# Macaron layer on one core: expert blocks handled in packs of up to four, with indirect transfers issued a pack at a time

**Profile.** The page is one execution under the profiler, slowest core; times in us unless marked ns, Lnnn a source line. Parts: engine busy times, 40 slices in busy tenths (PEclk is TensorE's granted clock), DMA queues, the critical chain, the costliest instruction groups (busy, mean ns, idle before and its releaser), DMA issues.

```text
span 415.2 us, 6711 instructions
## 1 busy us (share of the span) xinstructions
PE 278.6 (67%) x1985; PEld 253.5 (61%) x1986; DVE 152.0 (37%) x675; ACT 143.9 (35%) x280; POOL 159.5 (38%) x187
## 2 busy tenths in 40 slices
PE   3226359981399359997376781599718998878650
PEld 2216359971299259985165551499618998878640
DVE  5691015710111013574169651557002221312234
ACT  4212125521154035653133241275114564434220
POOL 4447710067414720007702477001760006566650
PEclk9999559996589658999575787789856999889785
DMA  7913231122195210111100011112211222222115
GB/s 252 321 34 95 52 33 34 34 59 57 44 211 183 58 44 27 38 41 46 52 6 0 2 44 51 47 33 58 83 51 55 76 66 70 59 70 77 57 38 171
DMA packets 34254, 29.33 MB, mean 71 GB/s; under 512 B 4824, under 2 KB 29152, under 8 KB 34224
## 3 DMA queue, kind: packets, MB, share of 16 engines
q1 hardware_dynamic: 29312, 18.65, 15.0%
q0 software_dynamic: 4768, 9.78, 9.8%
q10 hardware_dynamic: 144, 0.52, 0.3%
HBM read 15.68 MB, written 13.26 MB: 70 GB/s over the span
## 4 chain that ended last, share of the span: by engine, by line
PE 51%; another core or an unknown queue 18%; issue 13%; DVE 10%; DMA 3%; ACT 2%; ACTq 1%; POOL 1%; SPq 0%; DVEq 0%; POOLq 0%
PE bank L1073 20%; PE bank L1085 18%; PE bank L1064 3%; PE bank L1143 2%; DVE xs L871 2%; PE bank L1030 2%; PE bank L1123 2%; PE bank L1014 2%; PE bank L1107 1%; PE bank L1133 1%; ACT w_block L567 1%; DVE xa L732 1%; DMA router_rows<-in_L_ffn_router_w 1%; DMA y_rows<-final_rows 1%
## 5 line engine op out<-in xcount | busy, mean ns | idle before, releaser
L1073 PE MATMUL bank<-xT,w_block 128*128 128x128 f32 x736 | 113.8, 300 | 37.8 <-issue 27.0
L1073 PEld LDWEIGHTS bank<-xT,w_block 128*128 128x128 f32 x736 | 102.8, 214 | 41.4 <-issue 36.5
L1085 PE MATMUL bank<-w_sb,act 128*128 x736 | 109.2, 296 | 19.5 <-issue 11.2
L1085 PEld LDWEIGHTS bank<-w_sb,act 128*128 128x128 f32 x736 | 100.0, 211 | 23.9 <-issue 23.9
L573 ACT ACTIVATE act<-bank 128x512 f32<-128x512 f32 x92 | 54.9, 597 | 157.8 <-PE bank L1073 72.1
L857 DVE COPY yb<-bank 128x128 f32<-128x128 f32 x92 | 26.6, 290 | 183.9 <-PE bank L1085 91.6
L500 POOL DMA_INDIRECT y_rows<-slots_out,slot_of x48 | 45.9, 957 | 64.9 <-DMA slots_out<-yb 50.9
L476 POOL DMA_INDIRECT xb_first<-xn_rows,row_in x46 | 43.6, 949 | 57.7 <-issue 42.9
L567 ACT COPY w_block<-w_sb 128x512 f32 x92 | 56.4, 613 | 20.7 <-issue 20.4
L511 POOL DMA_INDIRECT final_rows<-yb,row_of x23 | 22.4, 974 | 52.0 <-DVE row_of L847 38.2
L844 DVE COPY xT<-bank 128x128 f32<-128x128 f32 x92 | 26.1, 283 | 20.4 <-remote 13.4
(11 more groups left out here) (124 smaller groups left out, 243.5 us busy)
## 6 DMA issues: line engine op xcount, KB each, us to landing
slots_out<-yb SPq DMA_DIRECT2D x69, 64.0 KB
w_sb<-in_L_ffn_w SPq DMA_DIRECT2D x8, 512.0 KB, 7.4
xb_numbered<-numbered_slots SPq DMA_DIRECT2D x23, 64.5 KB
slots_in<-w_sb SPq DMA_DIRECT2D x4, 368.0 KB
xb_numbered<-slots_in SPq DMA_DIRECT2D x23, 64.0 KB
numbered_slots<-numbered SPq DMA_DIRECT2D x3, 387.0 KB
xs<-in_L_attn_x SPq DMA_DIRECT2D x4, 256.0 KB, 3.4
out<-xs SPq DMA_DIRECT2D x8, 128.0 KB
```

Of the source, the lines that this page charges most:

```text
L1073: mm = nc.tensor.matmul(h_ps[k][:, q * P:(q + 1) * P], w1_block[c2 % UNROLL][:, q * P:(q + 1) * P], xT[c2 % UNROLL][:], start=True, stop=True)
L1085: mm = nc.tensor.matmul(y_ps[k][:, 0:D], act[c3 % UNROLL][:, q * P:(q + 1) * P], w2_sb[:, bass.ds(at + q * D, D)], start=(q == 0), stop=(q ...
```

**Starting point.**

- median of three runs: 418.84 us (416.03 to 419.93)
- profiled execution: 416.92 us, span 415.2 us
- granted TensorE clock, mean: 0.818
- TensorE matmuls busy: 278.6 us (67%)
- first and second products: 113.8 and 109.2 us
- VectorE, ScalarE, GpSimd busy: 152.0, 143.9, 159.5 us
- indirect transfers on GpSimd: 149, each about 0.95 us of issuing

**Reference program.**

```python
def _L0_ffn_ref(x, router_w, w1, w2):          # D = 128, H = 512, E = 8 experts
    xf = x.reshape(-1, d)
    probs = jax.nn.softmax(xf @ router_w.T, axis=-1)
    topv, topi = jax.lax.top_k(probs, 2)
    topv = topv / (topv.sum(axis=-1, keepdims=True) + 1e-09)
    cw = (jax.nn.one_hot(topi, e, dtype=xf.dtype) * topv[..., None]).sum(axis=1)
    h = jax.nn.gelu(jnp.einsum('td,edh->teh', xf, w1), approximate=False)
    y = jnp.einsum('teh,ehd->ted', h, w2)
    return jnp.einsum('te,ted->td', cw, y).reshape(b, s, d)

x = x + 0.5 * _L0_ffn_ref(_layernorm(x), router_w, w1, w2)
x = x + _L0_attn_ref(_layernorm(x), Qw, Kw, Vw)     # causal softmax attention, one head
x = x + 0.5 * _L0_ffn_ref(_layernorm(x), router_w, w1, w2)
```

**Patch.** Blocks are grouped in packs: each phase has packs of 1, 2, ten times 4, 2 and 1 blocks. The turned rows of a pack share one PSUM bank and one copy to SBUF, and so do its results, in one of two banks; first products have four banks. Weights of a block and Gelu results have eight buffers in place of four, packs of rows and of results three. One transfer stores a pack's results, and in the second phase one loads a pack's rows. The gathers of a pack wait until the pack two before it has been turned; the return of the first group is split in four parts, which wait for products and lie between the gathers of the last packs; the scatter for the last group waits at two points for products; four of that group's returns come before its first final stores and three behind each pack's. The loops of the second phase are unrolled.

```diff
+PACK = 4
+PACK_SIZES = [1, 2] + [PACK] * 10 + [2, 1]
+H_BANKS = 4
+WIDE_BUFS = 8
+PACK_BUFS = 3
+FETCH_SEMS = 4
...
-        xT_ps, h_ps, y_ps = bank[0:2], bank[2:4], bank[4:6]
+        xT_ps, y_ps = bank[0], (bank[1], bank[4])
+        h_ps = (bank[2], bank[3], bank[5], bank[6])
...
+        FIRST_RETURN = 11
+        FIRST_RETURN_WAITS = (29, 33, 37, 41)
+        FETCHED_AMID = ((11,), (12, 13), (), ())
+        LAST_SCATTER_WAITS = {3: 12, 6: 15}
+        RETURNED_FIRST, RETURNED_BESIDE = 4, 3
...
+            def store(n):
+                k, size = n % PACK_BUFS, len(blocks_of(n))
+                sp.wait_ge(y_copied, n + 1)
+                there = slots_out[group_of_pack(n)][rows_of_pack(n), :].rearrange("(j p) d -> p j d", p=P)
+                sp.dma_start(there, yb_pack[k][:, 0:size, :]).then_inc(y_stored[k], 16)
...
-            def gather_in(g):
-                pool.wait_ge(xn_stored[g], 16)
-                pool.wait_ge(rows_known, g + 1)
-                for b in range(MAX_BLOCKS):
-                    c = g * MAX_BLOCKS + b
-                    if c >= UNROLL:
-                        pool.wait_ge(x_fetched[c % UNROLL], 16 * (c // UNROLL))
-                    if g:
-                        pool.wait_ge(xT_ready, b + 1)
+            def gather_in(n):
+
+                g = group_of_pack(n)
+                if n in (0, GROUP_PACKS):
+                    pool.wait_ge(xn_stored[g], 16)
+                    pool.wait_ge(rows_known, g + 1)
+                if n > 2:
+                    pool.wait_ge(xT_ready, n - 1)
+                for c in blocks_of(n):
+                    b = c % MAX_BLOCKS
                     pool.indirect_dma_start(
                         xb_first[:, b, :], None, xn_rows[g],
-                        bass.IndirectOffsetOnAxis(ap=row_in[g][:, b:b + 1], axis=0)).then_inc(x_fetched[c % UNROLL], 16)
+                        bass.IndirectOffsetOnAxis(ap=row_in[g][:, b:b + 1], axis=0)).then_inc(x_fetched[n % FETCH_SEMS], 16)
...
                 for t in range(GT):
+                    if r == 3 and t in LAST_SCATTER_WAITS:
+                        pool.wait_ge(h_ready, BLOCKS + LAST_SCATTER_WAITS[t])
                     for k in range(TOP):
...
             normalise_rows(0)
-            gather_in(0)
-            gather_in(1)
-            for p in range(GROUPS):
-                for _ in gather(p):
-                    pass
+            for n in range(FIRST_RETURN):
+                gather_in(n)
+            returning = gather(0)
+            for i in range(GT // 2):
+                pool.wait_ge(h_ready, FIRST_RETURN_WAITS[i])
+                some_of(returning, TOP * GT // 4)
+                for n in FETCHED_AMID[i]:
+                    gather_in(n)
+            for _ in chain(returning, gather(1)):
+                pass
...
             returning = gather(2)
-            assert len([b for b in range(MAX_BLOCKS) if b % FINAL_PACE]) >= TOP * GT
-            for b in range(MAX_BLOCKS):
-                store_final(b)
-                if b % FINAL_PACE:
-                    next(returning, None)
+            some_of(returning, RETURNED_FIRST)
+            for n in range(LAST_PACKS, 2 * PACKS):
+                store_final(n)
+                some_of(returning, RETURNED_BESIDE)
+            for _ in returning:
+                pass
...
+                def copy_y(n):
+                    columns = slice(0, len(blocks_of(n)) * D)
+                    before = n - PACK_BUFS
+                    dve.wait_ge(y_ready, n + 1)
+                    if before >= LAST_PACKS:
+                        dve.wait_ge(final_stored[n % PACK_BUFS], 16 * transfers_until(before, LAST_PACKS, PACK_BUFS))
+                    elif before >= 0:
+                        dve.wait_ge(y_stored[n % PACK_BUFS], 16 * packs_until(before, 0))
+                    v.tensor_copy(yb_pack[n % PACK_BUFS][:].rearrange("p j d -> p (j d)")[:, columns],
+                                  y_ps[n % 2][:, columns]).then_inc(y_copied, 1)
...
+                turn(m * PACKS)
+                beside(0)
+                beside(1)
+                for n, turn_at in first_product_at(m):
+                    behind = len(blocks_of(n - 1)) if n > m * PACKS else 0
+                    for j in range(max(len(blocks_of(n)), behind)):
+                        if j < len(blocks_of(n)):
+                            first_product(n, j)
+                        if j == turn_at and n < last_pack:
+                            turn(n + 1)
+                        if j < behind:
+                            second_product(n - 1, j)
+                        if j < len(blocks_of(n)):
+                            beside(PACK_STARTS[n] + j - first + 2)
+                for j in range(len(blocks_of(last_pack))):
+                    second_product(last_pack, j)
```

More of the change, by code:

```diff
@@ L39 @@
 MAX_BLOCKS = (GT * P * TOP + (P - 1) * E) // P
[L40 to L46, removed]
-BLOCKS = GROUPS * MAX_BLOCKS
+OFFSETS = 4
+BLOCKS = GROUPS * MAX_BLOCKS
+PACK = 4
+PACK_SIZES = [1, 2] + [PACK] * 10 + [2, 1]
+assert sum(PACK_SIZES[:7]) == MAX_BLOCKS and sum(PACK_SIZES) == BLOCKS
+PACKS = len(PACK_SIZES)
+GROUP_PACKS = PACKS // GROUPS
+PACK_STARTS = [m * BLOCKS + sum(PACK_SIZES[:n]) for m in range(2) for n in range(PACKS)]
+LAST_PACKS = 2 * PACKS - GROUP_PACKS
+H_BANKS = 4
+WIDE_BUFS = 8
+PACK_BUFS = 3
+FETCH_SEMS = 4
 FILL_PARTS = 4
@@ L127, in macaron @@
         expert_at = sb("expert_at", [1, BLOCKS], I32)
-        xb_numbered = [sb(f"xb_numbered{k}", [P, D + 1]) for k in range(UNROLL)]
-        xb = [a[:, 0:D] for a in xb_numbered]
+        xb_pack = [sb(f"xb_pack{k}", [P, PACK, D + 1]) for k in range(PACK_BUFS)]
         xb_first = sb("xb_first", [P, MAX_BLOCKS, D])
         row_of = sb("row_of", [P, MAX_BLOCKS], I32)
[L134 to L137, removed]
+        xT_pack = [sb(f"xT_pack{k}", [P, PACK * P]) for k in range(2)]
+        w1_block = [sb(f"w1_block{k}", [P, H]) for k in range(WIDE_BUFS)]
+        act = [sb(f"act{k}", [P, H]) for k in range(WIDE_BUFS)]
+        yb_pack = [sb(f"yb_pack{k}", [P, PACK, D]) for k in range(PACK_BUFS)]
         y_rows = [sb(f"y_rows{g}", [P, GT, TOP, D]) for g in range(GROUPS)]
@@ L149, in macaron, with h_of @@
         bank = [ctx.enter_context(nc.psum_tensor(f"bank{k}", [P, 512], F32)) for k in range(8)]
-        xT_ps, h_ps, y_ps = bank[0:2], bank[2:4], bank[4:6]
+        xT_ps, y_ps = bank[0], (bank[1], bank[4])
+        h_ps = (bank[2], bank[3], bank[5], bank[6])
+        def h_of(c):
+            return h_ps[c % BLOCKS % H_BANKS]
         router_ps, route_ps = bank[6], bank[7]
@@ L159, in macaron @@
         UNIT_BANKS = 6
-        qw_kw_T_ps, qk_w_ps = bank[6][:, 0:2 * D], bank[6][:, 2 * D:3 * D]
+        qw_kw_T_ps, qk_w_ps = bank[7][:, 0:2 * D], bank[7][:, 2 * D:3 * D]
         x_in = [[sem(f"x_in{g}{h}") for h in range(2)] for g in range(GROUPS)]
@@ L179, in macaron @@
         second_copied, row_known = sem("second_copied"), sem("row_known")
-        final_stored = [sem(f"final_stored{k}") for k in range(UNROLL)]
+        final_stored = [sem(f"final_stored{k}") for k in range(PACK_BUFS)]
         final_loaded = [sem(f"final_loaded{q}") for q in range(GT // 2)]
@@ L183, in macaron @@
         gathered = [[sem(f"gathered{g}_{t}") for t in range(GT)] for g in range(GROUPS)]
-        x_fetched = [sem(f"x_fetched{k}") for k in range(UNROLL)]
-        x_loaded = [sem(f"x_loaded{k}") for k in range(UNROLL)]
-        y_stored = [sem(f"y_stored{k}") for k in range(UNROLL)]
+        x_fetched = [sem(f"x_fetched{k}") for k in range(FETCH_SEMS)]
+        x_loaded = [sem(f"x_loaded{k}") for k in range(PACK_BUFS)]
+        y_stored = [sem(f"y_stored{k}") for k in range(PACK_BUFS)]
         xT_ready, xT_copied = sem("xT_ready"), sem("xT_copied")
@@ L234, in macaron @@
         RANKS_BESIDE = 7
-        FIRST_TRANSPOSES_BESIDE = 0, 2
-        COPIES_BESIDE = 1, 3
+        FIRST_TRANSPOSES_BESIDE = 0, 1
+        COPIES_BESIDE = 0, 1
         FIRST_LOGITS_BESIDE = 4
@@ L239, in macaron @@
         FIRST_ROWS_BESIDE = 15
-        FIRST_FILL = 20
-        TURN_W_BESIDE, QK_W_BESIDE = 17, 19
+        FIRST_FILL = 6
+        TURN_W_BESIDE, QK_W_BESIDE = 19, 21
         FIRST_PIECES = (0, 1, 5, 6, 7, 10, 11, 12, 13, 14, 15, 16)
-        FIRST_COMBINES = (36, 39, 42, 44)
-        FIRST_NORM = 45
+        FIRST_COMBINES = (36, 39, 42, 45)
+        FIRST_NORM = 46
         RSTD_OF_ROWS = {0: 1, 2: 4}
-        FINAL_PACE = 5
-        LAST_GROUP = 2 * BLOCKS - MAX_BLOCKS
-        ALONE = 0
@@ L252, in nth @@
[L252 to L300, removed]
@@ new lines, in macaron, with blocks_of, pack_of, group_of_pack @@
+        FIRST_RETURN = 11
[3 more added lines that the diff above has]
+        RETURNED_FIRST, RETURNED_BESIDE = 4, 3
+        LAST_COMBINES = (34, 43)
+        def blocks_of(n):
+            return range(PACK_STARTS[n], PACK_STARTS[n] + PACK_SIZES[n % PACKS])
+        def pack_of(c):
```

(264 more changed lines are left out.)

39 lines of the change are left out of this document (3 added, 36 removed).

**Predicted.** TensorE sets the pace where fed, but unbroken indirect transfers starve it through late stores. Idle time falls 28 us, the higher clock saves 13, packs take back 3: 38 us less, so 381 us, range 352 to 405.

**Outcome.** Change in run time: -11.7%.

The changed kernel takes 369.17 us (median of four runs, 367.92 to 371.52) where the kernel before takes 418.6 us: a ratio of 0.883, with a 95% interval of 0.877 to 0.890. It is 49 us faster.

A forecast was written before the change was run, and what follows sets the result against it.

The forecast's parts named there:

- 61 us of idle TensorE beside 72 unbroken transfers: Four expert-phase stretches where GpSimd issues indirect transfers without a break: TensorE stands still 20.8, 16.9, 11.2 and 12.3 us.
- the price per transfer: TensorE idle time per indirect transfer in the expert phases: 0.76 us in unbroken runs, 0.38 us beside blocks.
- a chain through the stores: During gather runs, sync-queue issues take 27.92 us and a copy freeing a result buffer waits 17.49 us, read as its store.
- The sync queue's 27.92 us: Four issues of the sync queue during one run of gathers, said to take 27.92 us in all.
- at most four gathers come in a row: Gather order after the change: the next four wait for turned rows, so stores can land in between.
- little part: Packs: three packs of results give stores more room than four blocks; filling and draining may take back 3 us.
- the rate of 0.38 us: Idle per paced transfer, from 348 to 402 us (12.8 us beside 34 transfers); 72 would cost 27 us, not 55.
- The term for the clock: In the four idle stretches, 47.3 us of matmuls would run at 0.95 in place of 0.68: 13 us less.
- a gain in the second phase: Idle time beside the second phase's scatter, 12.3 us of the 61 us, was counted among what pacing would shrink.

**Why the prediction was right, and which of its steps failed.**

**The main cause.** The time fell because GpSimd's indirect transfers in the first expert phase now come in short, paced runs, mostly of four. With only their pacing taken out of the changed kernel, it took 419.6 us, as long as before (ratio 0.9988, interval 0.9938 to 1.0039); with it, 369.2 us. Pacing alone, without the packs, took 388.3 us. The result lies in the forecast range of 352 to 405 us, 12 us under the likeliest 381 us. The prediction named the cause: it read 61 us of idle TensorE beside 72 unbroken transfers, and said that breaking the runs would take 28 us of it away. Its mechanism was wrong, as the next paragraph shows, but the price per transfer that it read from rows doesn't depend on the mechanism. That the number fits so well is in part luck: its terms come to about 32 us for the first phase, which gave 45, and to about 9 us for the second, which in the end gave nothing.

**Failed step: a chain through the stores.** The prediction let the stores land late and hold up result buffers. With a result buffer of its own for each block of the first phase, the kernel before still took 417.2 us, and the copies of results still waited 16.7 us. What is late in a run is TensorE's own result. The timeline of the kernel before, around a run of 20 gathers from 84.3 to 108.9 us, a group of first products and the Gelu behind it:

```profile
90.54 1.12 PE L1073 MATMUL bank<-xT,w_block 128*128 128x128 f32 x8
...
112.55 0.60 ACT L573 ACTIVATE act<-bank 128x512 f32<-128x512 f32 x1 [16.73 <-remote]
```

By its row the group ends at 91.66 us; ScalarE, idle since 95.82 us, starts on it at 112.55 us. Away from the runs the same step takes 0.04 us (a group ends at 84.13 us, its Gelu starts at 84.17 us). The sync queue's 27.92 us, which the prediction read as slow issuing, were four issues merged into one row of the timeline: each takes 0.33 us, and the later ones came late because the copies did. The third of them, behind the copy of 106.86 us:

```profile
107.18 0.33 SPq L337 DMA_DIRECT2D slots_out<-yb  x1
```

The Trainium skill, in "DMA: Bandwidth & Descriptors", section "Issuing engines are not separate DMA queues", says that transfers from all issuers end up on the same 16 DMA engines and interleave there; that sharing isn't what cost time here: with the first phase's gathers made plain transfers of the same size from GpSimd, the kernel before took 375.4 us, and TensorE was fully busy beside them from 60 to 87 us at 203 GB/s. In "GPSIMD Engine Reference", section "Key points", it says that GpSimd shares its SBUF interfaces with VectorE and contends with VectorE instructions in a 2-port mode or with two SBUF inputs; in the long runs a VectorE copy out of a bank kept its 0.29 us, and the engine that was late was TensorE.

**Why short runs cost little.** The delay needs some time to build up: a group of first products that ended 2.0 us into the run of 20 was seen 0.1 us later, the next, 3.9 us into it, 6.1 us later. Behind a short run it is soon made up. A run of four in the kernel after, with the products and Gelus around it (rows of the other products left out):

```profile
79.24 0.95 POOL L465 DMA_INDIRECT xb_first<-xn_rows,row_in  x1 [1.66 <-PE bank L1091]
...
81.48 1.06 PE L1103 MATMUL bank<-xT_pack,w_block 128*128 128x128 f32 x8
...
83.00 0.95 POOL L465 DMA_INDIRECT xb_first<-xn_rows,row_in  x1 [0.31 <-issue]
...
84.88 0.60 ACT L577 ACTIVATE act<-bank 128x512 f32<-128x512 f32 x1 [2.36 <-PE bank L1103]
85.06 1.06 PE L1103 MATMUL bank<-xT_pack,w_block 128*128 128x128 f32 x8
```

The products of 81.48 us are seen at 84.88 us, 0.9 us after the last transfer of the run is issued, and TensorE has other products to issue meanwhile. Beside the runs of four, first products are seen 2.3 us late at most, and ScalarE waits 2.9 us at most; in the run of 20 it waited 16.7 us. The prediction's "at most four gathers come in a row" doesn't hold throughout: eleven gathers in a row start the phase, from 25.8 to 39.5 us, and near its end eight, six and five transfers follow one another, with products up to 6.4 us late.

**What the packs are for.** The prediction gave them little part. Pacing without packs took 388.3 us, packs without pacing 419.6 us, both 369.2 us. Two things are different with packs. Four banks for first products and eight buffers for Gelu results give TensorE room to go on through a late result: it was busy for 40.0 of 40 us from 60 to 100 us, beside runs of four, against 37.8 us with paced single blocks. And the runs themselves come out shorter: under the same waits, the last transfers of the first phase come in runs of 8, 6, 5 and 4 with packs, and of 8, 8, 2 and 9 with single blocks. Beside the run of eight that comes first in both, TensorE is idle for 2.6 us with packs and 3.1 us without. Beside the later eight and nine of the single blocks it is idle for 3.3 and 4.7 us, beside the six, five and four with packs for 0.8, 0.7 and 0.0 us. ScalarE waited up to 8.2 us for finished products beside that run of nine, and in the first phase with packs 4.5 us at most. How the packs' 19 us divide between room and shorter runs, and which of the banks and the buffers gives the room, wasn't tried.

**Mis-sized: what idle time remains.** The prediction charged each paced transfer 0.38 us, a rate read where runs of four to seven lay beside single blocks. In the first phase after, the 12.6 us of idle time from 22 to 139 us include some 6 us ahead of the first block, which leaves about 6.6 us for 62 transfers, near 0.1 us each. For the first phase the rate of 0.38 us forecast 21 us less idle time; measured were 37 us less (49.3 to 12.6 us). The term for the clock was about right: for the first phase's three stretches of idle TensorE it came to some 11 us, and TensorE's busy time in the whole phase fell by 8.8 us.

**Failed step: a gain in the second phase.** The 12.3 us of idle time beside the second phase's scatter were part of the sum. That stall did shrink, to 2.3 us (24.7 of 27 us busy), but two losses stand against it. At the phase's start TensorE waits for whole packs' copies, 0.69 and 1.43 us, and runs at a granted clock of 0.67 until 246 us, mostly the lower of its two levels; in the kernel before, the clock was 1.00 from five us after the phase's first product. That the packs' waits keep the clock low there isn't shown by a run of its own. And GpSimd now sets the end: its last final store starts 12 us after the last product, where it was 4 us before, in one run of 14 final stores and returns from 341 to 359 us:

```profile
357.76 0.96 POOL L502 DMA_INDIRECT final_rows<-yb_pack,row_of  x1 [0.30 <-issue]
```

So 9 us gained on TensorE came back as 9 us at the end.

**Open.** What in an indirect transfer holds up TensorE isn't shown. Its results may be late, or only the news of them; a group of first products in the run of 20 took 5.7 us where 1.06 us is usual, which speaks for the first, but the ends of matmuls are modelled in the trace.

**What to carry to other kernels.**

Don't read a long unnamed wait behind matmuls as a store or a missing buffer before you have looked at what GpSimd does in that stretch: line up its indirect transfers with the time from the end of a product to its consumer's start. Break long runs of indirect transfers by waits on the consumer's progress, four or so at a time, and give the products enough banks and buffers to bridge 2 to 4 us of late results; here neither half alone gave the full gain. Then see in the trace how long the runs came out: where a wait is already met when GpSimd comes to it, two short runs join into a long one. When TensorE gets faster, look at what GpSimd still has to issue behind the last product.

**What the runs showed of the hardware.**

Unbroken indirect transfers from GpSimd, 1.25 us apart, delay TensorE's results for much of the run, at only some 66 GB/s: in a run of 20 that lasted 24.6 us, one group of products was seen 20.9 us after its row ends, and ScalarE waited 16.7 us. Plain transfers of the same size from the same engine, 0.54 us of issuing each against 0.95 us, didn't, at 203 GB/s. The other engines' own work kept its length in the runs (0.60 us a Gelu, 0.29 us a copy).
